# Macaron block on one core: five table leaves of the decode move to GpSimd, raw weights split piece by piece, and the order of the work is written anew

## Chip, cores and metric

One core of a Trainium2 chip. The metric is the device time in microseconds (us) of one launch. The engines are named as the profile names them: PE (TensorE), ACT (ScalarE), DVE (VectorE), POOL (GpSimd) and SP (SyncE, which starts the DMAs here).

## What is computed

The input x has 2048 tokens of C = 256 channels. A feed-forward network with table weights is added at half weight, then RWKV attention and channel mix, then the same network again:

```python
def ffn(x):
    w = lambda idx: lut[idx]
    h = silu(x @ w(gate_idx).T) * (x @ w(up_idx).T)
    return h @ w(down_idx).T
x = x + 0.5 * ffn(layernorm(x))
x = x + rwkv(layernorm(x))
x = x + 0.5 * ffn(layernorm(x))
```

The table lut has 16 entries; gate_idx and up_idx are 688 x 256 and down_idx is 256 x 688. Inside rwkv there is one more layer norm for each half. The first half mixes each token with the one before it three ways, makes k, v and r from the mixes, runs the weighted recurrence over the tokens (running maximum, exponentials, quotient), multiplies with sigmoid(r) and with Wo. The second half, the channel mix, makes relu(ck @ Wck.T) squared times Wcv.T, and multiplies with sigmoid(cr @ Wcr.T).

## The kernel before

The tokens are cut into eight chunks of 256. Every engine has its own program, one block of Python per engine, written out by hand in the order in which it runs; what has to wait for another engine waits on a counting semaphore. Nothing reorders the work, so the order of the calls is the schedule. Products of high precision are made of three products: an operand is cast to a short format (the high half, by ACT: `split_hi`, L733), what is left is a low half (by DVE or POOL), and high x high, low x high and high x low are added up.

**Decode.** The 16-entry table is resolved in nine slices (`ORDER`: gate/up and down weights, the eighth narrower). For a slice, `bit` (DVE, L1150) takes the lowest bit of each index; eight leaves, one for each pair of neighbouring table entries, are base + bit x difference; `take_mask` (L1156) takes the other three bits; `choose` (DVE, L1161, the predicated copy of L1168) picks among eight, four and two leaves; `weight_hi` (ACT, L748) and `weight_lo` (DVE, L1172) make the halves. ACT makes the leaves in `leaves_of` (L736, activation of L743). Slice 0 alone has leaves 3, 2 and 1 from POOL (`first_leaves`, L1680):

```python
for j in (3, 2, 1):
    ins = pool.tensor_scalar(leaves[0][:, j, :], bit0[0][:, 0:W], lutd[:, j:j + 1], lutb[:, 2 * j:2 * j + 1],
                             ALU.mult, ALU.add)
```

Leaves and bits have two buffers, used in turn: a slice's leaves wait for the choices of the slice two before (`v_sel`), its bits for that slice's leaves (`a_leaf`, `g_leaf`). Meanwhile the first feed-forward network of chunks 0 to 3 runs on PE with the slices that are there (`early_transposes`, L424, `early_gate_up`, L434, `early_down`, L453); `early_stats` (DVE, L1178), `early_rsqrt` (POOL, L1689) and `early_normalise` (ACT, L755) make its normalised input, two chunks at a time.

**The late chunks and the main stages.** Stage A is the first network of chunks 4 to 7 (transposes of kind 0, three gate/up products, `down`). Then each chunk passes `time_mix` (L479, three products into bankA, bankB and bankC), the recurrence (`wkv_state`, L1255, `wkv_exps` on ACT, L834, scans, `wkv_sigmoid`, `wkv_reciprocal`, `wkv_ratio` on DVE), `att_out` (L538), `cr` (L544), `ck` in four pieces (L551), `cv` in four (L491), and stage C, the second network (transposes of kind 3). The channel mix's input is made by `channel_dx` (L1360), `cmix_whole` (L1321), `cmk_hi` (ACT, L867) and `cmk_lo` (DVE, L1329). `third` (L1348) and `last` (L1366) are residual sums on DVE. The weights Wck and Wcv arrive raw in six pieces (two of 1024 elements to a partition, four of 512) and are split by `split_late_raws` (ACT, L799) and `split_raws` (POOL, L1699).

Chunks are worked on in an overlapped way: block `it` runs the time mix of chunk it, the channel mix of it-1 and stage C of it-2. Blocks 3 to 6 come from a function `steady(it)` on each engine (PE L564, ACT L902, DVE L1391, POOL L1796); ahead of them and behind, the calls stand one by one.

## Time and profile before

| | |
|---|---|
| median of 3 runs | 429.55 us (429.3 to 429.56) |
| profiled execution | 429.1 us |
| its span, first to last instruction | 427.3 us |
| PE busy | 381.7 us (89%) |
| DVE busy | 323.3 us (76%) |
| ACT busy | 290.0 us (68%) |
| POOL busy | 200.6 us (47%) |
| mean granted clock of PE | 0.976 |

Rows of a timeline give the start in us from the first instruction, the duration in us (of a whole run of equal instructions where the row ends in x2 or more), engine, line, operation and what it makes from what. Brackets name the idle time of that engine just ahead of the row, and the engine and tile whose signal ended it. Durations of neighbouring rows overlap a little, as instructions are pipelined. In the table of windows a row has the stretch, its length, the busy time of PE, of PE's weight load, of DVE, ACT and POOL with their instruction counts, the granted clock as a share of full speed, and the DMA share and rate.

### The profile page before, as it was taken

The page shows a single profiled execution, that of the slowest core. Times are in us where ns is not written, and L with a number is a line of the kernel's source. Part 1 is how long each engine was busy: PE and PEld are TensorE (multiplying, and loading weights), DVE is VectorE, ACT ScalarE, POOL GpSimd, SP SyncE. Part 2 cuts the span into 40 slices and gives each one's busy share as a digit, 9 for nine tenths or more (in the row PEclk, how much of TensorE's full clock was granted, in tenths as well). Part 3 has the DMA queues.
Part 4 walks back from the last instruction along what each step waited for, and adds up shares of the span by engine and source line. Part 5 has one row for each costly group of instructions (what it writes and reads, how often), then busy time and mean ns, then how long its engine had stood idle before and what let it go on. Part 6 is the DMA issues. An engine that isn't in the chain of part 4 may idle for free. (4 is left out here: it accounts for less than half of the span.)

```text
span 427.3 us, 7557 instructions
## 1 busy us (share of the span) xinstructions
PE 381.7 (89%) x2644; PEld 352.4 (82%) x2644; DVE 323.3 (76%) x586; ACT 290.0 (68%) x518; POOL 200.6 (47%) x284
## 2 busy tenths in 40 slices
PE   0259899997993999999999999999999999999986
PEld 0237688687982789999999999999999999999975
DVE  4889997643848679688889979979979988754322
ACT  5999977554799286488397487577677668455423
POOL 5400000166583545646357566575574654745513
PEclk9997999999997699999999999999999999999999
DMA  7900003020000000000000000000000000000000
GB/s 212 302 6 1 2 0 118 7 74 2 2 0 0 2 1 2 2 0 2 0 27 2 2 26 2 1 17 11 1 2 25 2 2 26 2 2 25 2 26 25
DMA packets 10245, 10.21 MB, mean 24 GB/s; under 512 B 1456, under 2 KB 8800, under 8 KB 10208
## 3 DMA queue, kind: packets, MB, share of 16 engines
q1 hardware_dynamic: 10208, 9.74, 7.3%
q8 instruction: 21, 0.34, 0.3%
q14 instruction: 16, 0.13, 0.1%
HBM read 7.64 MB, written 2.10 MB: 23 GB/s over the span
## 5 line engine op out<-in xcount | busy, mean ns | idle before, releaser
L1761 POOL TENSOR_TENSOR hid_lo<-hval,hid_hi 128x512 fp32r<-128x512 f32 x56 | 75.5, 1360 | 47.9 <-ACT hid_hi L733 47.9
L396 PE MATMUL gu<-z_hi,w_gu_hi 128*128 128x256 f32 (+1 forms) x264 | 68.3, 290 | 2.8 <-ACT z_hi L733 2.4
L396 PE MATMUL gu<-z_hi,w_gu_lo 128*128 128x256 f32 (+1 forms) x264 | 65.2, 279 | 0.0
L733 ACT CAST hid_hi<-hval 128x512 fp32r<-128x512 f32 x68 | 41.9, 617 | 29.1 <-DVE hval L1253 15.8
L396 PEld LDWEIGHTS gu<-z_hi,w_gu_hi 128*128 128x128 f32 (+1 forms) x264 | 49.3, 187 | 4.0 <-issue 2.8
L743 ACT ACTIVATE leaf<-bits,lutb,lutd 128x512 f32<-128x512 int32 (+1 forms) x69 | 48.2, 771 | 3.9 <-DVE bits L1154 3.2
L396 PEld LDWEIGHTS gu<-z_hi,w_gu_lo 128*128 128x128 f32 (+1 forms) x264 | 49.3, 187 | 0.3
L1724 POOL TENSOR_TENSOR veps<-mv,eps 128x2 f32<-128x2 f32 x20 | 4.0, 199 | 94.6 <-DVE mv L1229 87.6
L396 PE MATMUL gu<-z_lo,w_gu_hi 128*128 128x256 f32 (+1 forms) x264 | 44.3, 278 | 0.0
L1243 DVE TENSOR_TENSOR hval<-sil,gu 128x512 f32<-128x512 f32 x24 | 16.2, 674 | 26.9 <-ACT sil L878 24.6
L396 PEld LDWEIGHTS gu<-z_lo,w_gu_hi 128*128 128x128 f32 (+1 forms) x264 | 36.4, 187 | 0.1
L878 ACT ACTIVATE sil<-gu 128x512 f32<-128x512 f32 x24 | 14.4, 598 | 28.3 <-PE gu L396 28.2
L1792 POOL TENSOR_TENSOR kv_m<-ex,state 128x512 f32<-128x512 f32 x8 | 9.9, 1242 | 49.7 <-DVE state L1283 49.7
L396 PE MATMUL gu<-cmk_hi,w_ck_hi 128*128 128x256 f32 x128 | 33.0, 291 | 0.0
L396 PE MATMUL gu<-w_down_hi,hid_hi 128*128 128x256 f32 x120 | 31.2, 290 | 1.6 <-ACT w_tail L733 1.6
L396 PE MATMUL gu<-cmk_hi,w_ck_lo 128*128 128x256 f32 x128 | 31.5, 279 | 0.0
L396 PE MATMUL bankC<-w_cv_hi,hid_hi 128*128 128x256 f32 x128 | 31.0, 279 | 0.0
L396 PE MATMUL bankC<-w_cv_lo,hid_hi 128*128 128x256 f32 x128 | 30.8, 277 | 0.0
L396 PE MATMUL gu<-w_down_lo,hid_hi 128*128 128x256 f32 x120 | 30.2, 282 | 0.0
L1310 DVE RECIPROCAL kv_m<-n 128x256 f32<-128x256 f32 x16 | 27.2, 1729 | 0.2
L1253 DVE TENSOR_TENSOR hval<-sil,gu 128x512 f32<-128x512 f32 x32 | 21.1, 673 | 5.9 <-ACT sil L886 5.9
L396 PEld LDWEIGHTS gu<-w_down_hi,hid_hi 128*128 128x128 f32 x120 | 22.9, 191 | 2.1 <-DVE hval L1246 2.1
(199 smaller groups left out, 1137.9 us busy)
## 6 DMA issues: line engine op xcount, KB each, us to landing
out<-xs SPq DMA_DIRECT2D x8, 256.0 KB, 2.1
w_sq<-in_square SPq DMA_DIRECT2D x5, 256.0 KB, 3.5
xs<-in_x SPq DMA_DIRECT2D x2, 512.0 KB, 4.9
xs<-in_x SPq DMA_DIRECT2D x4, 256.0 KB, 5.5
raw_ck<-in_wck SPq DMA_DIRECT2D x2, 512.0 KB, 4.3
raw_cv<-in_wcv SPq DMA_DIRECT2D x4, 256.0 KB, 3.5
idx_gu<-in_gate SPq DMA_DIRECT2D x5, 128.0 KB, 3.8
idx_gu<-in_up SPq DMA_DIRECT2D x5, 128.0 KB, 4.4
```

Source lines behind the costliest of these rows:

```text
L396: mm = pe.matmul(o, l, m, start=first, stop=last, skip_group_check=True)
L733: return act.copy(dst, src)
L743: ins = act.activation(leaves[n % 2][:, j, 0:cols(n)], bit0[n % 2][:, 0:cols(n)], ACT.Identity, bias=lutb[:, 2 * j:2 * j + 1], scale=lutd[ ...
L878: act.activation(sil[:, SLOTS[i]], flat(gate), ACT.Silu).then_inc(a_sil[s], 1)
L1243: dve.tensor_tensor(h, g, flat(up), ALU.mult).then_inc(v_h[s], 1)
L1253: dve.tensor_tensor(hval[:, q], sil[:, q], flat(ck_bank(g)), ALU.mult).then_inc(v_h2, 1)
L1310: dve.reciprocal(kv_m[:, f], n2[:, f]).then_inc(v_rc, 1)
L1724: pool.tensor_tensor(veps[:, k], mv[:, k, :, 1], eps[:, 0:TT], ALU.add).then_inc(g_ve[k], 1)
L1761: pool.tensor_tensor(hid[1][:, hid_pair(tile)], whole, hid[0][:, hid_pair(tile)].bitcast(F32), ALU.subtract).then_inc(lo_of(stage, p, 1)[0 ...
L1792: pool.tensor_tensor(kv_m[:], ex[:, 2], state[:, 2, :, 0:CT], ALU.mult).then_inc(g_d1, 1)
```

## The change

1. POOL makes leaf 1 of slices 1 to 5 as well; ACT makes seven leaves there instead of eight. `first_leaves` becomes `pool_leaves(n, js)`, which waits for the bits of its slice and for the choices two slices back; `bit` and `choose` count POOL's leaves too.
2. The loads of the raw weights count on a semaphore each, and ACT casts a piece at a time; POOL makes the low halves in the same pieces.
3. The calls of PE, ACT, DVE and POOL stand in a new order, in the decode, in the stretch up to the steady blocks, in the steady blocks and at the end.

```diff
+        l_late = [sem(f"l_late{n}") for n in range(KC + KH // 2)]
...
+        POOL_LEAVES = 6
...
-            def split_late_raws():
-                act.wait_ge(l_late, 16 * NRAW)
-                for raw, hi, _ in raws:
+            def split_late_raws(n0, n1):
+                for n in range(n0, n1):
+                    raw, hi, _ = raws[n]
+                    act.wait_ge(l_late[n], 16)
                     split_hi(hi, raw).then_inc(a_raw, 1)
...
-            def first_leaves():
+            def pool_leaves(n, js):
 
                 pool.wait_ge(v_lutd, 1)
-                pool.wait_ge(v_bit, 1)
-                for j in (3, 2, 1):
-                    ins = pool.tensor_scalar(leaves[0][:, j, :], bit0[0][:, 0:W], lutd[:, j:j + 1], lutb[:, 2 * j:2 * j + 1],
-                                             ALU.mult, ALU.add)
+                pool.wait_ge(v_bit, n + 1)
+                need(pool, v_sel, 3 * (n - 1))
+                for j in js:
+                    ins = pool.tensor_scalar(leaves[n % 2][:, j, 0:cols(n)], bit0[n % 2][:, 0:cols(n)], lutd[:, j:j + 1],
+                                             lutb[:, 2 * j:2 * j + 1], ALU.mult, ALU.add)
                 ins.then_inc(g_leaf, 1)
...
-                need(dve, g_leaf, int(n == 2))
+                need(dve, g_leaf, min(n - 1, POOL_LEAVES))
...
-                    dve.wait_ge(g_leaf, 1)
+                    dve.wait_ge(g_leaf, min(n + 1, POOL_LEAVES))
```

Of the new order on DVE, the start of the decode, the steady block and the end:

```diff
             take_mask(0, 0)
-            take_mask(0, 2)
             bit(0)
             early_stats(0)
+            take_mask(0, 2)
             bit(1)
+            early_stats(1)
             take_mask(0, 1)
+            bit(2)
             choose(0, 0)
-            early_stats(1)
             choose(0, 1)
             choose(0, 2)
...
+            take_mask(8, 0)
+            take_mask(8, 2)
             weight_lo(7)
             early_product(4, 0)
-            take_mask(8, 1)
-            take_mask(8, 0)
             choose(8, 0)
             choose(8, 1)
-            take_mask(8, 2)
             choose(8, 2)
...
                 channel_dx(c)
-                last(d)
                 cmix_whole(c, 0)
                 cmix_whole(c, 1)
+                last(d)
                 cmk_lo(c)
...
             cmix_whole(7, 0)
+            third(6)
             cmix_whole(7, 1)
-            third(6)
+            third_stats(6)
             cmk_lo(7)
-            third_stats(6)
```

On ACT, the normalisation of the first late chunk goes from behind the decode to between the last slices' leaves, an exponential on a dummy tile that loads the table (`warm`) from ahead of the first late silu to behind it, and two calls change places behind the first attention output:

```diff
             wkv_exps(1, 0)
             wkv_exps(1, 1)
+            cmk_hi(0)
             sigmoid_exp(1)
...
                 affine(2, c, xn2, v_cy2, a_cy2, a_xn2, "ln2_w", "ln2_b", [(v_cm, upto(2, 1, c))])
+                normalise(3, f, z03_tok, xs[:, f], [(p_t[0], min(a, LATE)), (p_t[3], f)])
                 wkv_exps(b, 0)
-                normalise(3, f, z03_tok, xs[:, f], [(p_t[0], min(a, LATE)), (p_t[3], f)])
                 cmk_hi(c)
```

The order on POOL, from the first leaf on. Before, the three leaves of slice 0 (`leaf`) are followed by the two small chains (mean and inverse deviation, `veps` to `nbias`) of the early chunks:

```order
L1685 TENSOR_SCALAR leaf<-bits,lutd,lutb 128x512 x3
L1691 TENSOR_TENSOR veps<-mv,eps 128x4
L1692 TENSOR_TENSOR nmean<-mv,minus 128x4
L1694 TENSOR_TENSOR rstd<-veps,mhalf 128x4
L1697 TENSOR_TENSOR nbias<-nmean,rstd 128x4
L1691 TENSOR_TENSOR veps<-mv,eps 128x4
```

and with the change:

```order
L1695 TENSOR_SCALAR leaf<-bits,lutd,lutb 128x512 x3
L1701 TENSOR_TENSOR veps<-mv,eps 128x4
L1702 TENSOR_TENSOR nmean<-mv,minus 128x4
L1704 TENSOR_TENSOR rstd<-veps,mhalf 128x4
L1707 TENSOR_TENSOR nbias<-nmean,rstd 128x4
L1695 TENSOR_SCALAR leaf<-bits,lutd,lutb 128x512 x2
L1701 TENSOR_TENSOR veps<-mv,eps 128x4
```

The leaves of slices 1 and 2 stand between the two chains now; those of slices 3 to 5 follow the second chain.

The order on ACT around the casts of the raw weights (`w_ck_hi`, `w_cv_hi`) in stage A. Before:

```order
L733 CAST hid_hi<-hval 128x512
L733 CAST tail_a<-hval 48x256
L733 CAST w_ck_hi<-raw_ck 128x1024 x2
L733 CAST w_cv_hi<-raw_cv 128x512 x4
L733 CAST z_hi<-bankT 128x512
L838 ACTIVATE ex<-ng 128x512
```

and with the change:

```order
L814 ACTIVATE z_tok<-xs,nbias,rstd 128x256 x2
L882 ACTIVATE sil<-gu 128x512
L736 CAST w_cv_hi<-raw_cv 128x512
L884 ACTIVATE sil<-gu 128x256
L885 ACTIVATE sil<-gu 48x256
L736 CAST w_cv_hi<-raw_cv 128x512
L736 CAST hid_hi<-hval 128x512
L736 CAST z_hi<-bankT 128x512
L736 CAST hid_hi<-hval 128x512
L736 CAST tail_a<-hval 48x256
L736 CAST w_cv_hi<-raw_cv 128x512
L842 ACTIVATE ex<-ng 128x512
```

One piece is cast at the end of the decode, one ahead of these rows, three within them and the last behind the sigmoid's exponential; one stands directly ahead of the recurrence's exponentials (`ex`). On PE the gate product A0 of chunk 2, which stood ahead of the second and third time-mix product of chunk 0, stands between them.

The order on PE in a steady block, from the end of `down` (`w_tail`) on. Before:

```order
L402 MATMUL gu<-w_tail,hid_lo 128x256 x4
L402 MATMUL bankB<-mix,w_sq 128x256 x4
L402 MATMUL bankC<-mix,w_sq 128x256 x4
L475 MATMUL bankT<-ident,z_tok 128x128 x4
L396 MATMUL gu<-cmk_hi,w_ck_hi 128x256
```

and with the change:

```order
L405 MATMUL gu<-w_tail,hid_lo 128x256 x4
L478 MATMUL bankT<-ident,z_tok 128x128 x4
L405 MATMUL bankB<-mix,w_sq 128x256 x4
L399 MATMUL gu<-cmk_hi,w_ck_hi 128x256
```

The first channel mix product (`cmk_hi`) comes one time-mix product (`bankC`) sooner; that one follows it. At the block's other end the third `cv` product moves from behind stage C's last gate product to ahead of its second, so that only one `cv` stands ahead of the next block.

## Rows read from the trace of the kernel before

**Rows 1.** Busy time by windows: engines' busy us (instructions), PE clock, DMA, GB/s.

```profile
40.00:50.00 10.00, 8.39 (x38) 6.75 (x37) 9.74 (x16) 10.00 (x16) 0.00 (x0) 1.00 0.00 0
...
130.00:140.00 10.00, 2.68 (x15) 2.21 (x14) 9.43 (x14) 8.61 (x16) 2.50 (x2) 0.67 0.00 0
...
220.00:230.00 10.00, 10.00 (x72) 9.48 (x71) 9.12 (x19) 8.75 (x17) 3.62 (x5) 1.00 0.08 26
```

**Rows 2.** Timelines of ACT and POOL, leaves: start, us, engine, line, operation, count.

```profile
30.88 4.33 ACT L743 ACTIVATE leaf<-bits,lutb,lutd 128x512 f32<-128x512 int32 x6
...
5.99 2.28 POOL L1685 TENSOR_SCALAR leaf<-bits,lutd,lutb 128x512 f32<-128x512 int32 x3 [3.11 <-DVE bits L1154]
```

**Rows 3.** Timeline of DVE in decode, idle time before in brackets.

```profile
9.60 2.44 DVE L1168 COPY_PREDICATED leaf<-bits,leaf 128x2048 f32<-128x2048 int32 x1 [0.21 <-issue]
...
17.21 0.43 DVE L1154 TENSOR_SCALAR bits<-idx_gu 128x512 int32<-128x512 int32 x1 [1.16 <-ACT leaf L743]
...
26.29 2.44 DVE L1168 COPY_PREDICATED leaf<-bits,leaf 128x2048 f32<-128x2048 int32 x1 [1.37 <-ACT leaf L743]
...
35.30 2.52 DVE L1168 COPY_PREDICATED leaf<-bits,leaf 128x2048 f32<-128x2048 int32 x1 [0.59 <-DVE bits L1159]
...
75.05 0.40 DVE L1159 TENSOR_SCALAR z_tok<-idx_d 128x512 int32<-128x512 int32 x1
```

**Rows 4.** DMA issues from 4 to 5.2 us: count, KB, us to landing.

```profile
xs<-in_x SPq DMA_DIRECT2D x1, 512.0 KB, 5.4
```

**Rows 5.** Timeline of PE at the end of decode.

```profile
76.93 0.68 PE L449 MATMUL gu<-z0q_hi,w_gu_hi 128*112 128x512 f32 x2 [0.78 <-ACT w_dr L733]
```

**Rows 6.** Timelines of ACT and PE around the casts and the first attention output.

```profile
114.62 2.00 ACT L733 CAST w_ck_hi<-raw_ck 128x1024 fp32r<-128x1024 f32 x2
...
116.52 2.18 ACT L733 CAST w_cv_hi<-raw_cv 128x512 fp32r<-128x512 f32 x4
...
122.23 1.89 PE L402 MATMUL bankB<-mix,w_sq 128*128 128x256 f32 x8
...
122.62 1.28 ACT L878 ACT_TABLE_LOAD   x1
...
138.54 3.78 PE L402 MATMUL bankA<-w_sq,ng 128*128 128x256 f32 x8 [7.32 <-DVE ng L1314]
```

**Rows 7.** Timeline of PE, two later waits.

```profile
155.79 0.67 PE L402 MATMUL bankC<-w_sq,cmix 128*128 128x256 f32 x2 [0.78 <-ACT er L854]
...
191.48 0.74 PE L396 MATMUL gu<-cmk_lo,w_ck_hi 128*128 128x256 f32 x4 [0.35 <-DVE cmk_lo L1147]
```

**Rows 8.** Timelines of DVE, PE and ACT in the first steady block.

```profile
218.81 1.12 DVE L1363 TENSOR_TENSOR dxc<-xn 128x512 f32<-128x512 f32 x1
...
219.65 1.89 PE L402 MATMUL bankB<-mix,w_sq 128*128 128x256 f32 x8
...
220.58 1.79 DVE L1318 SCALAR_TENSOR_TENSOR cmix<-dxc,par,xn 128x256 f32<-128x256 f32 x4
...
221.37 1.89 PE L402 MATMUL bankC<-mix,w_sq 128*128 128x256 f32 x8
...
222.40 0.62 ACT L733 CAST cmk_hi<-cmix 128x512 fp32r<-128x512 f32 x1 [0.25 <-DVE cmix L1318]
...
223.46 0.37 PE L396 MATMUL gu<-cmk_hi,w_ck_hi 128*128 128x256 f32 x1
```

**Rows 9.** Timelines of DVE, ACT and PE in the last channel mix tile.

```profile
382.24 0.69 DVE L1351 SCALAR_TENSOR_TENSOR th<-th,bankC 128x512 f32<-128x512 f32 x1
...
382.24 0.62 ACT L733 CAST cmk_hi<-cmix 128x512 fp32r<-128x512 f32 x1 [2.47 <-DVE cmix L1318]
...
382.93 0.37 PE L396 MATMUL gu<-cmk_hi,w_ck_hi 128*128 128x256 f32 x1
```

**Rows 10.** Timeline of POOL, a small product beside a choice and alone.

```profile
10.50 1.57 POOL L1697 TENSOR_TENSOR nbias<-nmean,rstd 128x4 f32<-128x4 f32 x1
...
84.42 0.20 POOL L1730 TENSOR_TENSOR nbias<-nmean,rstd 128x2 f32<-128x2 f32 x1
```

More of the change, by code:

```diff
@@ L181, in build @@
         leaves = [leaf0, leaf1]
-        l_par, l_lut, l_sq, l_late = (sem(f"l_{n}") for n in ("par", "lut", "sq", "late"))
+        l_par, l_lut, l_sq = (sem(f"l_{n}") for n in ("par", "lut", "sq"))
+        l_late = [sem(f"l_late{n}") for n in range(KC + KH // 2)]
         l_gu = [sem(f"l_gu{k}") for k in range(KI)]
@@ L653, in _ @@
             ck(0, 1, 1)
-            transposes(0, 3, z03_tok, (v_zl[0], 4))
             ck(0, 2, 1)
             ck(0, 3, 1)
+            transposes(0, 3, z03_tok, (v_zl[0], 4))
             cv(0, 0)
@@ L698, in _ @@
             ck(6, 2, 7)
+            transposes(3, 5, z03_tok, (v_zl[3], 6))
+            cv(6, 0)
+            cv(6, 1)
             ck(6, 3, 7)
-            cv(6, 0)
             gate_up(("C", 0), 5, 7)
-            cv(6, 1)
             att_out(7)
@@ L705, in _ @@
             gate_up(("C", 2), 5, 7)
+            transposes(2, 7, z12_tok, (a_xn2, 8))
             cv(6, 2)
-            transposes(2, 7, z12_tok, (a_xn2, 8))
             cv(6, 3)
@@ L992, in _ @@
             weight_hi(8)
+            split_late_raws(0, 1)
+            early_silu(5, 0)
             down_hi(1)
-            early_silu(5, 0)
             down_hi(2)
-            normalise(0, 0, z03_tok, xs[:, EARLY + 0], [(p_t[0], 0)])
             early_silu(5, 1)
             decay()
-            act.activation(warm[:], mhalf[:, 0:TT], ACT.Exp)
             z_hi(0, 0, 0)
@@ L1002, in _ @@
             silu(("A", 0), 0, -2)
-            normalise(1, 0, z12_tok, xs[:, 0], [(p_t[2], -1)])
+            act.activation(warm[:], mhalf[:, 0:TT], ACT.Exp)
             hidden_hi(("A", 0), 0, [(p1_dn, EARLY * KI), (p_dn[0], 0)])
@@ L1524, in _ @@
             product(("A", 1), 0, -2)
+            product(("A", 2), 0, -2)
             stats_x1(1)
-            product(("A", 2), 0, -2)
             z_low(0, 1)
@@ L1647, in _ @@
             relu_square(6, 3, 7)
+            product(("C", 0), 5, 7)
             second(7)
-            product(("C", 0), 5, 7)
             second_stats(7)
@@ L1830, in _ @@
             hidden_lo(("A", 2), 1)
-            split_raws(0, NRAW)
+            split_raws(2, 3)
+            rsqrt(0, 3)
+            split_raws(3, 4)
+            split_raws(4, 5)
             denominator(0)
+            split_raws(5, 6)
             hidden_lo(("A", 0), 2)
@@ L1865, in _ @@
             steady(6)
+            both(6)
             rsqrt(3, 5)
@@ L1870, in _ @@
             hidden_lo(("M", 2), 6)
-            both(6)
             normed(7)
+            rsqrt(2, 7)
             hidden_lo(("M", 3), 6)
-            rsqrt(2, 7)
             hidden_lo(("C", 0), 5)
@@ L1878, in _ @@
             rsqrt(3, 6)
-            both(7)
             hidden_lo(("M", 0), 7)
@@ L1883, in _ @@
             hidden_lo(("M", 3), 7)
+            both(7)
             hidden_lo(("C", 0), 6)
```

372 lines of the change are left out of this document (191 added, 181 removed).

## Prediction

> **What bounds the kernel now.** I read the table of busy time by windows first, then the timeline of each engine around the places that the change edits, then TensorE's own rows with the idle time before them. In the table [rows 1] the reader is to see three kinds of stretch. While the table weights are decoded (40 to 50 us) ACT is busy for 10.00 of 10 us, DVE for 9.74 and PE for 8.39: ACT is the fullest, but DVE is so close behind that ACT cannot be sped up alone for long. At 130 to 140 us PE is busy for 2.68 of 10 us and its granted clock is 0.67 (a mean between the levels 1.2 and 2.4 GHz): the first time-mix tile holds it up. From 150 us on the table reads like the last row of the group, PE 10.00 of 10 at clock 1.00. In that part a wait on another engine that opens is paid in full, and a wait on DVE, ACT or POOL that shrinks pays nothing unless PE was the one who waited.
>
> **The decode stage.** A leaf costs ACT 0.7 us (six in a row took 4.33, which is 0.72 each with the last one's tail), and POOL 0.76 (2.28/3) [rows 2]. The change takes five leaves of full width from ACT: −5 × 0.7 = −3.5 on ACT's queue. The leaf's other side is DVE's chooser. On DVE I look for what it waits for [rows 3]: a leaf only twice, 1.16 us at 17.21 and 1.37 at 26.29; its own mask (0.59 at 35.30); and near the end it takes the last slice's third mask (75.05) between two choices, 0.4 us on its path to the last weight. So with DVE's work unchanged at most 1.16 + 1.37 + 0.59 + 0.4 = 3.5 can be had. The new order spends some of it. The second batch of statistics now stands ahead of the first choice instead of behind it. The input that it reads was issued at 4.9 us and took 5.4 to land [rows 4], so statistics (before, they filled the time from the end of that choice, 9.60 + 2.44, to the next one; I take 1.7) and two small operations put the first choice near 12.7 instead of 9.60. The statistics' own time only changes places; the other 1.4 us are a wait for the transfer. It is paid out of the 1.16 that DVE waited for a leaf, so slice 1's choices start about when they did, near 18.3: the 1.16 is gone. ACT meets the same wait at its first weight cast, with the time that its leaf has saved. What is left is 1.37 + 0.59 + 0.4 = 2.4, less 0.3, an allowance of mine, because a normalisation on ACT is put ahead of the last leaves: **−2.1**. PE can take it: between 40 and 50 us it idles for 1.6 of 10 us [rows 1], and its last wait of the stage, 0.78 at 76.93 [rows 5], is for that chain's end. Bounds: 0 (DVE gains nothing) to −3.9 (all five leaves and the mask). I take the value near the middle, by DVE's rows rather than ACT's.
>
> The five leaves on POOL lie in time in which POOL has nothing to do; each waits for the bits of its slice and for the choices two slices back. POOL's second small rsqrt now stands behind two leaves, one of which waits for slice 0's last choice (17.0); it ends near 20, and ACT's second normalisation, which wants it, comes later; if that cover went, ACT would wait for the excess.
>
> **The casts of the raw weights.** Before, ACT casts all six pieces in one block, 2.00 + 2.18 us from 114.62, and the recurrence's exponentials, the next gate's silu and the sigmoid stand behind it; the chain through DVE's reciprocal ends at the attention's output product, for which PE waits 7.32 us [rows 6]. Spread over ACT's gaps from the end of decode on, the block could save up to 4.18. But PE's gate product of that chunk now stands behind one more time-mix product (it ended before 122.23, where that time-mix product started), so its silu, which ran behind the table load of 122.62 at 123.9, can come at most about 1.7 sooner, and the exponentials' second half stands behind it. I take **−1.5**, bounds 0 and −4.2. The splits on POOL keep their number; loads on SP keep their order and only count on six semaphores. The idle time of PE before the attention's output stays, and with it the lower clock. In this stretch ACT gets two table loads more (1.28 each [rows 6]), around an exponential warm-up put between two silus; I cost them at nothing, because PE there has three gate products queued and later waits for the weight tail anyway. Without that cover one load would go on the path.
>
> **Behind the attention's output.** The second chunk's sigmoid now has one more cast ahead of it (the channel mix input, some 0.5 us), and PE waits for that sigmoid already, 0.78 at 155.79: **+0.5**. PE's wait of 0.35 at 191.48 goes, as the low half of that input is now made ahead of the scans: **−0.35** [rows 7].
>
> **The steady block, four times.** PE's order becomes: transposes of stage 3, second time-mix product, first channel mix product, third time-mix product. Take the block in which these rows stand [rows 8]; the tile ahead of it ends as all blocks of the change do. PE started the second and third time-mix product 1.72 apart (219.65, 221.37), so it would want the first channel mix product at 223.46 − 1.72 = 221.74. DVE's difference runs from 218.81 to 219.93. Without the final sum between, the four mixes of 1.79 end at 221.7, and ACT's cast (0.62, nearly all of it needed) at about 222.25. So PE waits about **0.5** in each block, +2.0 in all. Bounds per block: 0 (if DVE is earlier by half a microsecond, as it would be if that difference took 0.7, as DVE's other operations of the size do [rows 9]) and 1.3 (the cast as late as before: 222.40 + 0.62 = 223.0). The normalisation of stage 3 is moved ahead of two exponentials on ACT; those are wanted by DVE's scans only after the low half, and hide it.
>
> **The end.** In the last channel mix tile the two operations of the third residual (0.69 and another like it, 1.4) now stand between the two halves of the mix, where they stood behind them, and PE's product at 382.93 follows ACT's cast closely [rows 9]. Before, cast and product were 0.1 apart; the cast moves by 1.4, of which I allow 0.3 for PE's reaching the place later than now, by the waits above: **+1.1**, bounds 0 and 1.4. Other swaps (tail tiles, POOL's order within a block) fall where the engine idles: nothing.
>
> **Sum**: −2.1 − 1.5 + 0.5 − 0.35 + 2.0 + 1.1 = −0.35. Against the profiled execution (429.1; its span of 427.3 and 1.8 us around it) that is 428.75. The median of the runs is 0.45 above the profiled execution, so on the runs' scale I forecast 429.55 − 0.35 = **429.2 us**: no change that a measurement of this kernel can tell (0.2%, that is 0.86 us).
>
> **The port that DVE and POOL share.** The trace of before shows one meeting: POOL's small product at 10.50 took 1.57 us, where the like one at 84.42 took 0.20, and it ended at 12.07, as the choice on DVE ended (9.60 + 2.44 = 12.04); that choice took no longer than later ones (2.44 at 26.29) [rows 3, 10]. So there POOL paid, not DVE, and I put the leaves down at nothing on DVE. The Trainium skill, page "SBUF — State Buffer", section "Who interferes with whom", says that the pair is locked for a whole instruction by whoever came first, and that the other blocks fully; a leaf that starts ahead of a choice would hold up DVE. The row agrees for the case that DVE is first; no row shows the other. By the rule the sum would be that of the third rival.
>
> **Rivals.**
> 1. *The later waits don't open* (no +0.5, +2.0, +1.1): DVE's final sum is out of the way and the chain may be earlier than my block shows. Against it: each wait was worked out from a place where the producer ends after PE's new wish. −2.1 − 1.5 − 0.35 = −3.95: 425.6. Chance 0.22, faster.
> 2. *The channel mix product takes over as the waiting place* (the other side): four blocks at the upper bound 1.3 give 5.2 in place of 2.0: 432.4. It decides from 0.8 us of wait per block on (−0.35 + 4 × 0.3 = +0.85). For it: PE has no slack there. Against: the cast would have to stay as late as when the final sum stood ahead. Chance 0.12, slower.
> 3. *Leaves on POOL hold DVE.* Mechanism: a leaf starts just before the choice that DVE wants and DVE stands still for it. 5 × 0.76 = 3.8, decode gains turn into +1.7: 433.0. For it: DVE is full there. Against: only the leaves of slices 3 and 5 fall ahead of a choice by my timing, and the row shows POOL paying. Chance 0.05, slower.
> 4. *ACT's queue was the limit after all*: decode gives −3.9: 427.4. For it: ACT is as full as DVE. Chance 0.14, faster.
> 5. *Decode gains nothing*, DVE being the bound throughout and the leaves saved being waited away: 431.3. Chance 0.07, slower.
>
> **Numbers.** My forecast has 0.40, of which 0.28 is within 0.2% and 0.06 on each side. Faster 0.06 + 0.22 + 0.14 = 0.42; same 0.28; slower 0.06 + 0.12 + 0.05 + 0.07 = 0.30. Cases of both signs hold most of it; the forecast's own range is 428.2 to 430.4. The range 425.3 to 431.6 takes in rivals 1, 4 and 5 and leaves out 2 and 3 (0.17).
>
> **What would show it.** Right: the last wait of the decode stage (76.93) and all behind it about 2 us sooner; attention output about 3.6 sooner than 138.54 with an idle time before it that is still 6 us or more and a clock near 0.67; in each steady block a new idle time of about 0.5 before the first channel mix product, released by ACT's cast; about 1 us at the last one. Wrong: the attention's output sooner by 6 (then ACT's block was the whole wait), no wait in the steady blocks (rival 1), waits of 1 us there (rival 2), or choices on DVE of over 3 us in decode (rival 3).

## The result, and the profile after

| | before | changed |
|---|---|---|
| median of 14 runs each, same chip | 429.55 us (426.85 to 430.26) | 431.5 us (429.81 to 433.28) |
| ratio, 95% interval | | 1.0059 [1.0037, 1.0082] |
| profiled execution, its span | 429.1, 427.3 | 430.55, 428.8 |
| PE, DVE, ACT, POOL busy | 381.7, 323.3, 290.0, 200.6 | 379.1, 326.9, 288.0, 207.0 |
| mean granted clock | 0.976 | 0.991 |

The change makes the kernel slower by 0.6%, some 2.5 us. The forecast, 429.2 and no change, was wrong; 431.5 lies at the upper end of its range. The executions of each kernel fall in two groups some 2 to 2.5 us apart that go with the mean granted clock (before: some 427.7 at 0.984, 430.0 at 0.976; changed: mostly 430.4 at 0.991, 433 at 0.982 to 0.988), so that a profiled execution can stand on another side of its median than its rival.

The table of busy time by windows, changed kernel; columns as in [rows 1]:

```profile
40.00:50.00 10.00, 9.41 (x41) 7.23 (x40) 9.57 (x15) 8.90 (x14) 0.77 (x1) 1.00 0.01 2
...
130.00:140.00 10.00, 2.41 (x6) 1.96 (x7) 9.32 (x15) 5.94 (x11) 2.60 (x3) 0.72 0.00 0
140.00:150.00 10.00, 9.12 (x55) 7.68 (x54) 6.94 (x17) 6.97 (x12) 7.52 (x13) 0.94 0.01 2
...
220.00:230.00 10.00, 10.00 (x73) 9.56 (x72) 8.50 (x17) 6.11 (x13) 5.85 (x9) 1.00 0.09 29
```

and one window of the kernel before that [rows 1] leave out:

```profile
140.00:150.00 10.00, 9.12 (x35) 7.19 (x33) 5.59 (x15) 2.11 (x5) 6.62 (x13) 0.65 0.01 2
```

ACT is relieved as meant, 8.90 for 10.00 of 10 us in the decode and 5.94 for 8.61 at 130 to 140, and DVE is as full as it was (9.57 for 9.74, 9.32 for 9.43). At 140 to 150 us PE is equally busy in both (9.12), but gets 55 matmuls through instead of 35, at a clock of 0.94 instead of 0.65.

Where the time goes, by the start of the same work on PE in both profiled executions:

| place | before | changed | step | forecast |
|---|---|---|---|---|
| first late gate product (end of decode) | 88.08 | 87.46 | −0.62 | −2.1 |
| first attention output | 138.54 | 137.59 | −0.33 | −1.5 |
| transposes behind it | 148.60 | 145.84 | −1.81 | 0 |
| `cr` of chunk 0, behind the second sigmoid | 155.79 | 153.58 | +0.55 | +0.5 |
| first time-mix product of chunk 3 | 213.41 | 210.79 | −0.41 | −0.35 |
| the same of chunk 7, four blocks on | 346.10 | 345.85 | +2.37 | +2.0 |
| attention output of chunk 7 | 369.10 | 369.32 | +0.47 | 0 |
| last `ck` | 382.93 | 384.98 | +1.83 | +1.1 |
| last late transposes, end of span | 409.56, 427.3 | 411.13, 428.8 | −0.55 | 0 |

The steps add up to +1.5, the difference of the spans. The −1.81 behind the attention output is the clock: eight matmuls took 1.96 us at 142.23 in the changed kernel (below); the same eight took 3.75 in the kernel before:

```profile
143.20 3.75 PE L402 MATMUL bankA<-mix,w_sq 128*128 128x256 f32 x8 [0.88 <-DVE y L1377]
```

It stands in these two executions and need not in others; without it the steps make +3.3. The medians, +1.95, lie between.

PE's timeline of the changed kernel, the waits that the prediction spoke of:

```profile
87.46 0.39 PE L399 MATMUL gu<-z_hi,w_gu_hi 128*128 128x256 f32 x1 [0.68 <-ACT z_hi L736]
...
98.17 0.39 PE L399 MATMUL gu<-w_down_hi,hid_hi 128*128 128x256 f32 x1 [2.07 <-DVE hval L1255]
...
137.59 3.76 PE L405 MATMUL bankA<-w_sq,ng 128*128 128x256 f32 x8 [7.75 <-DVE ng L1323]
...
142.23 1.96 PE L405 MATMUL bankA<-mix,w_sq 128*128 128x256 f32 x8 [0.88 <-DVE y L1386]
...
153.58 1.97 PE L405 MATMUL bankC<-w_sq,cmix 128*128 128x256 f32 x8 [1.28 <-ACT er L858]
...
213.40 0.66 PE L478 MATMUL bankT<-ident,z_tok 128*128 128x128 f32 x4 [0.72 <-ACT z_tok L814]
...
253.71 0.39 PE L399 MATMUL gu<-cmk_hi,w_ck_hi 128*128 128x256 f32 x1 [0.35 <-ACT cmk_hi L736]
...
384.98 0.38 PE L399 MATMUL gu<-cmk_hi,w_ck_hi 128*128 128x256 f32 x1 [1.46 <-ACT cmk_hi L736]
```

Seven microseconds of waiting ahead of the attention output are still there (7.75, [rows 6]: 7.32). The wait for the second sigmoid went from 0.78 [rows 7] to 1.28. In the first steady block PE waits 0.72 for stage C's normalised input, in the other three 0.35 for the cast of the channel mix input (the row at 253.71; 0.35 and 0.36 in the two blocks behind), where it waited for nothing [rows 8]. At the end it waits 1.46 for that cast, where cast and product were 0.1 apart [rows 9].

### The profile page after: what moved, and what is told of

The parts are those of the page before. It is cut to its first block and busy times, and to the rows that moved or that the text cites. A ratio compares the mean times of both kernels' runs of the same rounds, so it can differ in the third digit from the quotient of the medians.

```text
span 428.8 us, 7558 instructions
## 1 busy us (share of the span) xinstructions
PE 379.1 (88%) x2644; PEld 349.8 (82%) x2644; DVE 326.9 (76%) x586; ACT 288.0 (67%) x515; POOL 207.0 (48%) x289
## 3 DMA queue, kind: packets, MB, share of 16 engines
q1 hardware_dynamic: 10208, 9.74, 7.2%
## 5 line engine op out<-in xcount | busy, mean ns | idle before, releaser
L1771 POOL TENSOR_TENSOR hid_lo<-hval,hid_hi 128x512 fp32r<-128x512 f32 x56 | 72.8, 1310 | 59.1 <-ACT hid_hi L736 59.0
L746 ACT ACTIVATE leaf<-bits,lutb,lutd 128x512 f32<-128x512 int32 (+1 forms) x64 | 45.0, 772 | 4.0 <-DVE bits L1163 3.3
L1734 POOL TENSOR_TENSOR veps<-mv,eps 128x2 f32<-128x2 f32 x20 | 5.5, 276 | 56.7 <-DVE mv L1238 56.6
L399 PEld LDWEIGHTS gu<-cmk_hi,w_ck_hi 128*128 128x128 f32 x128 | 24.0, 188 | 4.8 <-ACT cmk_hi L736 3.9
```

Source lines behind the costliest of these rows:

```text
L399: mm = pe.matmul(o, l, m, start=first, stop=last, skip_group_check=True)
L746: ins = act.activation(leaves[n % 2][:, j, 0:cols(n)], bit0[n % 2][:, 0:cols(n)], ACT.Identity, bias=lutb[:, 2 * j:2 * j + 1], scale=lutd[ ...
L1734: pool.tensor_tensor(veps[:, k], mv[:, k, :, 1], eps[:, 0:TT], ALU.add).then_inc(g_ve[k], 1)
L1771: pool.tensor_tensor(hid[1][:, hid_pair(tile)], whole, hid[0][:, hid_pair(tile)].bitcast(F32), ALU.subtract).then_inc(lo_of(stage, p, 1)[0 ...
```

## The experiments

The theory was that the leaves gain, and that the new order gives it back: in the decode by a late start, later by the waits in the steady blocks, at the end and around the sigmoid. The rivals were that the leaves themselves cost DVE time, that ACT's casts still hold up the attention output, and that the clock alone separates the kernels. Each ratio is to the kernel before, run in the same session.

### Leaves back on ACT, new order kept (e1)

```diff
-        POOL_LEAVES = 6
+        POOL_LEAVES = 1
...
-            leaves_of(1, (0,))
+            leaves_of(1, (1, 0))
...
-            pool_leaves(1, (1,))
-            pool_leaves(2, (1,))
```

and the same for the other slices.

> The changed kernel with leaf 1 of slices 1 to 5 on ACT again (GpSimd makes leaves for slice 0 alone), all else as changed. Theory D (DVE's choices bound the decode, ACT's saved time is waited away): within 0.8 us of the changed kernel, the last weight of the decode (PE's last wait, 76.3 us in the changed kernel) moves by less than 0.7. Theory A (ACT was the bound and the leaves gained, the new order lost it again): 2 to 3.5 us slower than the changed kernel. Theory L (leaves on GpSimd lock DVE's port): 1 us or more faster.

Measured: 434.27 us, 1.0125 [1.0093, 1.0157]. The intervals of this kernel and of the changed one do not meet, so by the medians the leaves gain in the new order: 0.66% between the ratios, 2.8 us. The profiles say less. The first late gate product came at 89.70, against 87.46, but the changed kernel was seen at up to 89.29 (e10, below), and that execution, which like this one has a low clock at 100 to 104 us (0.57; here 0.63), has a span of 432.0 us against 431.8 here. So how much is the leaves' own in the new order is not settled.

### Leaves alone, old order kept (e2)

The kernel before, with the diff of `pool_leaves` as it stands in the change, `leaves_of(n, (0,))` for n = 1 to 5, and on POOL

```diff
-            first_leaves()
+            pool_leaves(0, (3, 2, 1))
             early_rsqrt(0)
+            pool_leaves(1, (1,))
             early_rsqrt(1)
+            pool_leaves(2, (1,))
+            pool_leaves(3, (1,))
+            pool_leaves(4, (1,))
+            pool_leaves(5, (1,))
```

> The kernel before with nothing but the five leaves moved to GpSimd. Theory D: within 1 us of the kernel before (at most the 2.5 us that DVE waits for leaves, less what DVE then waits for otherwise); ACT's idle time in the decode grows by about 3. Theory A: 2.5 to 3.5 us faster. Theory L: slower.

Measured: 426.97 us, 0.9963 [0.9941, 0.9985], **faster than both kernels**. So part 1 of the change is a gain of 0.4%, and everything else in it costs 1.0%. The profiled execution is 2.2 us shorter than the one before; 0.6 of that is there at the decode's end, and 1.7 comes at 143 to 147 us, where the low clock of the kernel before lasts longer. Among executions of like mean clock (0.975 to 0.980) five of this kernel took 427.9 to 429.1 us and eleven of the kernel before 429.4 to 430.8, so about 1 us does not hang on the clock. PE's, DVE's and POOL's timelines of this kernel:

```profile
87.50 0.39 PE L398 MATMUL gu<-z_hi,w_gu_hi 128*128 128x256 f32 x1 [0.68 <-ACT z_hi L735]
...
25.58 2.49 DVE L1170 COPY_PREDICATED leaf<-bits,leaf 128x2048 f32<-128x2048 int32 x1 [0.70 <-ACT leaf L745]
...
34.08 3.02 DVE L1170 COPY_PREDICATED leaf<-bits,leaf 128x2048 f32<-128x2048 int32 x1
...
17.64 3.43 POOL L1688 TENSOR_SCALAR leaf<-bits,lutd,lutb 128x512 f32<-128x512 int32 x1
...
24.78 0.77 POOL L1688 TENSOR_SCALAR leaf<-bits,lutd,lutb 128x512 f32<-128x512 int32 x1 [3.71 <-DVE leaf L1170]
33.61 1.08 POOL L1688 TENSOR_SCALAR leaf<-bits,lutd,lutb 128x512 f32<-128x512 int32 x1 [8.06 <-DVE leaf L1170]
```

The wait of 1.37 for a leaf [rows 3] is 0.70, the 0.59 is gone, and the choice behind them starts at 34.08 for 35.30. But that choice takes 3.02 for 2.52: POOL's leaf had begun 0.5 before it, at 33.61. The one after slice 4's first takes 1.65 for 1.33, and of the 1.22 that slice 3 was ahead, slice 5 has 0.59 left (49.24 for 49.83). The decode ends at 87.50, as in the changed kernel. Against this profile, whose granted clock is low in nearly the same stretch (135 to 142 us; 134 to 141.5 in the changed kernel), the changed kernel is level at the decode's end, −0.4 at the attention output, +2.0 at the time mix of chunk 7, +4.3 at the last `ck` and +3.7 at the end. That is the whole difference of the two profiled executions (430.55 − 426.89 = 3.66), and it lies behind 210 us.

### First channel mix product behind the third time-mix product (e3)

```diff
                 time_mix(b, 1)
-                ck(c, 0, it)
                 time_mix(b, 2)
+                ck(c, 0, it)
```

> The changed kernel with the first channel mix product of the steady blocks behind the third time-mix product again (the transposes of stage 3 stay in front). If the wait of 0.35 us on ACT's cast in blocks 4 to 6 is a plain loss: it goes, and the time falls by about 1.1 us, each block's period from 33.68 to about 33.3. If the loss per block (0.55) is not that wait but something that the other edits of the block bring: the period stays above 33.5 and the time falls by less than 0.4.

Measured: 432.1 us, 1.007 [1.0042, 1.0097], no gain in the time. In the profile the three waits of 0.35 are gone, and their blocks take 33.0 to 33.1 us, as they did before. The first block keeps its wait for the normalised input (0.73) and its 34.0 us. The four take 133.2 us, against 135.1 in the changed kernel and 132.7 before. So three of the four parts of the step of +2.37 are this call's place, and the first block's +0.71 is not. But the same profile has a stretch at the end that the changed kernel's has not, as the table by windows shows, of this kernel:

```profile
412.00:416.00 4.00, 4.00 (x23) 4.00 (x22) 0.79 (x2) 0.00 (x0) 0.00 (x0) 0.57 0.21 69
```

and of the changed one:

```profile
412.00:416.00 4.00, 3.45 (x30) 3.48 (x31) 1.29 (x2) 0.86 (x2) 0.00 (x0) 1.00 0.20 66
```

At 0.57 of the clock PE is busy for all of 4 us and does 23 matmuls instead of 30; against the changed kernel it loses 1.6 us there.

### Third residual behind the second half of the mix, at the end (e4)

```diff
             cmix_whole(7, 0)
-            third(6)
             cmix_whole(7, 1)
-            third_stats(6)
+            third(6)
             cmk_lo(7)
+            third_stats(6)
```

> The changed kernel with the third residual of the chunk before last behind the whole channel mix input of the last chunk again. If that residual is what the last channel mix product waits for: its wait of 1.46 us shrinks to 0.1 or less and the time falls by 1.2 to 1.5 us. If the input itself is late (its own transposes or mean), the wait stays over 0.8 and the time falls by less than 0.6.

Measured: 430.93 us, 1.0043 [1.002, 1.0066]: 0.7 us less than the changed kernel by the ratios, but the intervals overlap. PE's timeline:

```profile
382.58 0.39 PE L399 MATMUL gu<-cmk_hi,w_ck_hi 128*128 128x256 f32 x1
```

The wait of 1.46 is gone, and the product comes 2.0 us sooner against the blocks ahead of it. Here too the clock is low near the end (0.62 at 410 to 414.5 us).

### Warm-up exponential ahead of the first late silu (e5)

```diff
             decay()
+            act.activation(warm[:], mhalf[:, 0:TT], ACT.Exp)
             z_hi(0, 0, 0)
...
             silu(("A", 0), 0, -2)
-            act.activation(warm[:], mhalf[:, 0:TT], ACT.Exp)
```

> The changed kernel with the table-loading exponential ahead of the first late silu again, as before. If the two table loads more are what PE's wait of 2.07 us at the first down product consists of: the second silu comes 1.3 to 2.6 us sooner, the wait shrinks to under 0.8, and the first attention output comes about 1.3 us sooner. If DVE and GpSimd limit that place: the wait stays over 1.5 and the attention output moves by less than 0.4.

Measured: 432.89 us, 1.0097 [1.0067, 1.0128]. PE's first `down` product waits 1.63 for DVE instead of 2.07 (before: 1.59), and the attention output follows the decode's end by 49.6 us instead of 50.1. So a table load between the silus was not quite hidden, as I had costed it; 0.44 us at that wait is its price, and the runs' time does not show it.

### All three put back (e6)

The edits of e3, e4 and e5 together.

> The changed kernel with three edits undone at once: the exponential, the first channel mix product of the steady blocks behind the third time-mix product, the third residual behind the last mix. If the waits add up: no wait on the channel mix cast is left, blocks 3 to 6 take 33.1 us each, and the kernel is 3 to 4.5 us faster than the changed one, at or below the kernel before. If what one saves another stage loses again (through the clock or a later wait): less than 2 us faster.

Measured: 430.23 us (426.55 to 432.98), 1.0028 [0.9999, 1.0056]. The three together take the ratio from 1.0059 half of the way back; the four blocks take 133.3 us and no `ck` waits for the cast any more. The three executions at a clock of 0.991 took 426.55, 426.98 and 428.16, five of the changed kernel at that clock 429.81 to 432.3. Those are of another session, whose runs of before had a median 1.65 higher, so it is a hint that the orders put back are worth 2 us or more where the clock is alike, and no more.

### The decode's order put back, leaves still on POOL (e7)

The calls of PE, ACT, DVE and POOL up to the end of the decode as they stood before; on DVE for instance

```diff
             bit(1)
-            early_stats(1)
             take_mask(0, 1)
-            bit(2)
             choose(0, 0)
+            early_stats(1)
             choose(0, 1)
```

> The changed kernel with the decode in the order of before (leaves still on GpSimd, its second small chain ahead of slice 2's leaf); all behind the decode as changed. Theory A (the leaves gain about 2 us, the new order of the decode loses them): the decode ends 1 to 2 us sooner than in the changed kernel. Theory D (DVE bounds the decode in either order): it ends within 0.5 us of the changed kernel.

Measured: 433.47 us, 1.0106 [1.0076, 1.0135]. The first late gate product came at 87.21, within 0.3 of the changed kernel's, and PE's clock was low in 30.5 to 38 us again (0.54), as it was in the kernel before (0.54). So with the leaves on POOL the decode's new order gains nothing over the old one: both end it within 0.3 us in these two executions, and the new order is seen later than that (e10, below).

### The exponentials ahead of the silu (e8 on e2, e9 on the changed kernel)

In both on ACT, which also saves two table loads,

```diff
             wkv_exps(0, 0)
-            silu(("A", 0), 2, 0)
             wkv_exps(0, 1)
+            silu(("A", 0), 2, 0)
```

and on DVE that chunk's product behind the second half of the scans.

> The kernel before with the five leaves on GpSimd and one more edit: ACT makes both halves of the first chunk's exponentials ahead of the first gate silu of the third late chunk (two table loads fewer), DVE's product of that gate behind the first scans. If ACT's table loads and silu on the chain are what the first attention output waits for: the output comes 2 to 2.5 us sooner than with the leaves alone (138.0), PE's idle time there falls from 7.3 to about 5, and the kernel is 1.5 to 3 us faster than with the leaves alone (426.97). If DVE's reciprocals or the gate product limit it: less than 0.7 sooner.

Measured: 427.36 us, 0.996 [0.9935, 0.9986], faster than both kernels, not to be told from e2. The attention output came at 137.24, 0.75 sooner than in e2, with the wait ahead of it down from 7.34 to 6.46: about a third of what I had expected.

> The changed kernel with the same edit. If the silu, which waits 1.75 us for PE there, is what kept the spread casts from paying: the first attention output comes 2.5 to 3.5 us sooner than 137.6 (the wait and two table loads go), and the kernel is 2 to 3.5 us faster than the changed one at the same clock. If the casts never stood in the way of that chain: under 1 us sooner.

Measured: 432.32 us, 1.0078 [1.0048, 1.0109]; the attention output is 0.9 sooner (wait 6.85 for 7.75), the time is not: between 141 and 146 us, where the granted clock stays at about half for some 3 us longer, the profiled execution falls from 0.90 ahead of the changed kernel's to 0.84 behind it. In the changed kernel no cast holds these exponentials up any more: they start 2.8 us sooner than before, at 116.27 for 119.08, behind a wait of 0.46 for DVE; the output came 0.95 sooner. In e9 the second half of them starts 3.6 us sooner still (119.69 for 123.33). ACT's and DVE's timelines show what sets the wait then, of the changed kernel:

```profile
127.41 1.28 ACT L882 ACT_TABLE_LOAD   x1
128.71 0.60 ACT L882 ACTIVATE sil<-gu 128x512 f32<-128x512 f32 x1
```

and of e9:

```profile
127.80 0.60 ACT L882 ACTIVATE sil<-gu 128x512 f32<-128x512 f32 x1 [3.40 <-PE gu L399]
...
129.63 0.69 DVE L1350 TENSOR_TENSOR dx<-xn 128x512 f32<-128x512 f32 x1 [0.51 <-ACT xn L828]
```

In the changed kernel the silu of that chunk's second gate product comes directly behind a table load, so there ACT's queue sets it. In e9 it comes 0.91 sooner and waits 3.40 for PE's own product. Behind it stand ACT's `xn`, for which DVE waits 0.51, and then 7.0 us of DVE's work without a wait, up to the input of the attention output. So with the exponentials out of the way PE waits, by way of ACT and DVE, for its own gate product; no run moved that product.

### The changed kernel once more (e10), and the early inputs first (e12)

> The changed kernel once more, for the place of PE's lower clock. If its two groups of times (430.4 and 432.9) are one more stretch at 1.2 GHz: an execution near 432.9 has a stretch of about 3.4 or 7 us more at half clock than the one near 430.4, in a place where PE is busy, and the waits are the same; one near 430.4 has the one stretch at 134 to 141 us.

Measured: 433.77 us, 3.2 more than the profiled execution above, with the same waits. It differs in two places. The first is the decode, PE's timeline:

```profile
22.66 2.05 PE L452 MATMUL gu<-z0q_hi,w_gu_hi 128*128 128x512 f32 x4 [5.78 <-ACT z0q_hi L736]
24.50 1.91 PE L452 MATMUL gu<-z0q_lo,w_gu_hi 128*128 128x512 f32 x4
26.21 1.91 PE L452 MATMUL gu<-z0q_hi,w_gu_lo 128*128 128x512 f32 x4
...
89.29 0.39 PE L399 MATMUL gu<-z_hi,w_gu_hi 128*128 128x256 f32 x1 [0.67 <-ACT z_hi L736]
```

In the profiled execution above the same three groups took 2.05, 1.63 and 1.10, so the full pace came back within them; here it came only behind them. The decode ended 1.8 us later: 0.5 of that was there ahead of these rows (22.66 for 22.14; DVE's second statistics, which wait for the input's transfer, start at 11.00 for 10.50), and the other 1.3 came behind the first group. The second is a stretch at 100 to 104 us with a granted clock of 0.57, where the other execution had 1.00; it makes another 1.3 (1.8 behind at 98 us, 3.1 at 105). Of the seven profiles that have the change's decode, three end it at 88.27 to 89.29 (e3, e6 and this one) and four at 87.17 to 87.48.

PE idles 5.8 us ahead of those rows, since ACT casts the early input `z0q_hi` behind the first leaves of slice 2. For e12 that cast was put directly behind the first weight's:

```diff
             weight_hi(0)
-            leaves_of(2, (7, 6))
             early_z_hi(0)
-            leaves_of(2, (5, 4))
             early_z_hi(1)
+            leaves_of(2, (7, 6))
+            leaves_of(2, (5, 4))
```

> The changed kernel with ACT's two input casts directly behind the first weight cast, ahead of four leaves of slice 2. PE's idle time ahead of its first gate product falls from 5.6 to about 3 us. If that idle time is what makes PE run the first product at half pace, for 3 us in one group of executions and for 6 in the other: the product is over by about 25.5 in all, the decode ends near 87 in all, and the median falls to the lower group's 430.4 or below. If the leaves put off there are what the decode is bound by: the decode ends 1 us or more later, 432 or more.

Measured: 432.48 us, 1.01 [1.0068, 1.0133]. PE's timeline:

```profile
18.93 2.04 PE L452 MATMUL gu<-z0q_hi,w_gu_hi 128*128 128x512 f32 x4 [2.01 <-ACT z0q_hi L736]
22.62 2.08 PE L452 MATMUL gu<-z0q_lo,w_gu_hi 128*128 128x512 f32 x4 [1.64 <-DVE z0q_lo L1156]
24.49 1.91 PE L452 MATMUL gu<-z0q_hi,w_gu_lo 128*128 128x512 f32 x4
```

The idle time fell to 2.01, and the matmuls still ran at the slow pace until about 26; the decode ended at 87.73, no sooner. That theory fell.

### A best version that was none (e11)

e8 with three orders taken from the change: slice 8's third mask early, the low half of the second channel mix input ahead of the scans, a tail cast ahead of a silu.

```diff
+            take_mask(8, 2)
             choose(8, 0)
...
-            wkv_scans(2, 0)
             cmk_lo(1)
+            wkv_scans(2, 0)
...
-            silu(("C", 1), 7, 9)
             hidden_hi(("C", 0), 7, [(p_dn[1], 7)])
+            silu(("C", 1), 7, 9)
```

> The kernel before with the five leaves on GpSimd, the exponentials' halves together, and three small pieces of the new order: the last slice's third mask ahead of its choices, the low half of the second chunk's channel mix input ahead of the scans, the first cast of the last tile ahead of the second silu. If each removes the wait that the trace shows at its place (0.44 on DVE, 0.35 and up to 0.75 on PE): 0.5 to 1.5 us faster than the kernel without them (427.36), at the same clock. If the clock or another producer takes it: within 0.5.

Measured: 429.61 us, 1.0011 [0.9987, 1.0035]: the gain of e8 is gone. PE's timeline has a wait that e8 has not,

```profile
201.98 0.39 PE L398 MATMUL gu<-z_hi,w_gu_hi 128*128 128x256 f32 x1 [1.27 <-DVE hval L1255]
```

while the 0.34 for `cmk_lo` that e8 still has is gone, and the clock was low at 410 to 414 us. That the move of `cmk_lo` makes the new wait, by delaying DVE, is likely, but it was not tried alone.

## Why the prediction was wrong

**The two gains were oversized; that is the failure.** −2.1 and −1.5 were forecast and −0.62 and −0.33 came.

*The step "what is left is 1.37 + 0.59 + 0.4".* I took DVE's waits for leaves and masks as its gain. One of them I read wrongly: the row at 35.30 puts its 0.59 down to the mask, but that mask had been done all this time, and ACT's six leaves end at 35.21 (30.88 + 4.33 [rows 2]), 0.09 ahead of the choice. So it was one more wait for ACT's leaves. And these waits lie ahead of 36 us; behind them DVE is full up to 65, as the tables by windows show, of the kernel before:

```profile
36.00:65.00 29.00, 27.39 (x119) 22.49 (x118) 28.40 (x44) 26.29 (x44) 1.75 (x4) 0.97 0.00 1
```

and of the changed one:

```profile
36.00:65.00 29.00, 26.00 (x112) 20.64 (x112) 28.36 (x41) 26.57 (x44) 4.86 (x5) 1.00 0.00 1
```

DVE has 0.6 of 29 us to spare there in both, so that little can be won within it. DVE's timeline in the changed kernel, the statistics and the first choice of slices 0 to 3 and 8, with what delays them:

```profile
10.50 1.40 DVE L1190 BATCH_NORM_STATS2 st<-xs 128x6 f32<-128x256 f32 x4 [1.00 <-DMA xs<-in_x]
...
12.87 2.44 DVE L1177 COPY_PREDICATED leaf<-bits,leaf 128x2048 f32<-128x2048 int32 x1
...
18.25 0.82 DVE L1156 TENSOR_TENSOR w_gu_lo<-leaf,w_gu_hi 128x512 fp32r<-128x512 f32 x1 [0.38 <-ACT w_gu_hi L736]
18.99 2.44 DVE L1177 COPY_PREDICATED leaf<-bits,leaf 128x2048 f32<-128x2048 int32 x1
...
26.00 2.47 DVE L1177 COPY_PREDICATED leaf<-bits,leaf 128x2048 f32<-128x2048 int32 x1
...
35.54 0.43 DVE L1163 TENSOR_SCALAR bits<-idx_d 128x512 int32<-128x512 int32 x1 [0.94 <-issue]
35.89 2.50 DVE L1177 COPY_PREDICATED leaf<-bits,leaf 128x2048 f32<-128x2048 int32 x1
...
70.88 2.47 DVE L1177 COPY_PREDICATED leaf<-bits,leaf 128x2048 f32<-128x2048 int32 x1 [0.78 <-ACT leaf L746]
```

The first choice starts at 12.87 (forecast: near 12.7) after a wait of 1.00 for the transfer. Slice 1's starts at 18.99, not 18.3, because the first weight's low half now stands ahead of it and waits for ACT. Slice 2's is 0.29 sooner than before (26.00 for 26.29 [rows 3]), slice 3's 0.59 later (35.89 for 35.30), behind a pause of 0.94 that the profile puts down to issue, and slice 8's 0.34 sooner (70.88 for 71.22) in spite of a wait of 0.78 for ACT's last leaf. ACT's and POOL's timelines show what lies behind both:

```profile
27.02 0.58 ACT L736 CAST z0q_hi<-bankB 128x512 fp32r<-128x512 f32 x1 [0.93 <-PE bankB L434]
...
31.82 3.63 ACT L746 ACTIVATE leaf<-bits,lutb,lutd 128x512 f32<-128x512 int32 x5
...
60.47 1.09 ACT L814 ACTIVATE z_tok<-xs,nbias,rstd 128x256 f32<-128x256 f32 x2 [0.71 <-POOL nbias L1740]
...
58.07 2.36 POOL L1740 TENSOR_TENSOR nbias<-nmean,rstd 128x2 f32<-128x2 f32 x1
```

The operation behind the pause (`bits`, 35.54) takes a buffer that ACT's leaves of slice 3 still read, and these end at 35.45, later than before (35.21) although they are one fewer: ACT had waited 0.93 for PE's transposes, which stand behind the slow matmuls near 22 us. In e2, with the old order, they end at 33.83. The last leaf of slice 8 is late on ACT too: the normalisation that the change puts ahead of it waits 0.71 for POOL, whose small product took 2.36 beside a choice (57.95), and takes 1.09 itself. My allowance for this was 0.3; DVE's wait of 0.78 is more than twice that. That call was not moved alone, so that the 0.78 would come back without it is argued from the rows.

The last choice of all then is 0.63 sooner (74.86 for 75.49); the moved mask, 0.4 [rows 3], accounts for the 0.29 between. So the two stalls that I counted, 1.37 and 0.59, gave back 0.3 at the last slice. In the old order (e2, e7) they gave back more at first, 1.22 at slice 3 in e2, and POOL's leaves took half of it, as below. There too slice 8's choice starts within 0.1 of the end of ACT's leaves (70.64 for 70.56 in e2, 71.22 for 71.13 in the kernel before), and DVE's own mask is done within 0.05 of them: relieving one of the two engines alone wins little there.

*The step "casts of the raw weights −1.5".* The casts are off the exponentials, which start 2.8 us sooner. But the silu behind them waits for its gate product, as feared, and PE's and ACT's timelines show it: the silu is at 122.84,

```profile
122.84 0.60 ACT L882 ACTIVATE sil<-gu 128x512 f32<-128x512 f32 x1 [1.75 <-PE gu L399]
```

against 123.9 before: 1.1 sooner instead of the 1.7 that I had called the most. And the exponentials were the limit for less than 1 us: e8 and e9 took that silu out of their way altogether and moved the output by only 0.75 and 0.9, up to where PE's own second gate product sets it.

*The warm-up "at nothing"* cost PE 0.48 at the first `down` product (2.07 for 1.59); e5 gives 0.44 of it back. It lies within the step from the decode to the attention output.

**The waits behind 150 us came close to the forecast.** Sigmoid: +0.5 against a wait 0.50 longer. The low half's 0.35: gone from its place, with a wait of 0.23 for DVE at 193.89 in its stead. Steady blocks: +0.5 each against +0.71, +0.57, +0.54 and +0.55. For the last three e3 shows that the place of the first channel mix product makes them. In the first block the wait is for the normalised input of stage C (0.72), whose transposes now stand ahead of the second time-mix product; the sum had no such wait, and that the block fits it all the same is luck. DVE's and ACT's timelines in the second block:

```profile
249.83 1.46 DVE L1372 TENSOR_TENSOR dxc<-xn 128x512 f32<-128x512 f32 x1
251.33 1.67 DVE L1327 SCALAR_TENSOR_TENSOR cmix<-dxc,par,xn 128x256 f32<-128x256 f32 x4
...
253.03 0.62 ACT L736 CAST cmk_hi<-cmix 128x512 fp32r<-128x512 f32 x1 [0.23 <-DVE cmix L1327]
```

The difference `dxc` took 1.46 here, longer than the 1.12 of [rows 8], while POOL ran a sum of 1.29 from 249.45. At the end the term was too small: +1.83 against +1.1, outside its bounds (0 and 1.4). DVE's and ACT's timelines there:

```profile
382.07 0.69 DVE L1360 SCALAR_TENSOR_TENSOR th<-th,bankC 128x512 f32<-128x512 f32 x1
382.80 0.69 DVE L1363 SCALAR_TENSOR_TENSOR xs<-th,xs 128x512 f32<-128x512 f32 x1
383.40 0.87 DVE L1327 SCALAR_TENSOR_TENSOR cmix<-dxc,par,xn 128x256 f32<-128x256 f32 x2
...
384.31 0.62 ACT L736 CAST cmk_hi<-cmix 128x512 fp32r<-128x512 f32 x1 [3.92 <-DVE cmix L1327]
```

The two operations stand ahead of the second half of the mix as said, and the cast starts at 384.31 for 382.24 [rows 9], 2.07 later; e4 takes the wait away. The allowance of 0.3 for PE being late had no ground: the wait of 1.46 is paid whole.

**The port of DVE and POOL.** I put the leaves down at nothing on DVE, from a row in which POOL paid. The runs show both directions. In e2 the leaf at 17.64, with DVE's masks running and a choice next (18.19, 2.43), took 3.43 where 0.77 is its time alone; a leaf that had begun at 33.61 made the choice at 34.08 take 3.02 instead of 2.52. In the changed kernel it is the same (a mask of 0.70 instead of 0.42 beside the leaf at 33.55, a choice of 2.76 instead of 2.44 beside the one at 41.57), and on a larger scale in stage A, where POOL's wide low halves are in progress as DVE starts, POOL's and DVE's timelines:

```profile
103.73 2.43 POOL L1713 TENSOR_TENSOR w_ck_lo<-raw_ck,w_ck_hi 128x1024 fp32r<-128x1024 f32 x1
...
104.37 2.34 DVE L1350 TENSOR_TENSOR dx<-xn 128x512 f32<-128x512 f32 x1
```

DVE's difference took 2.34 us, against 0.66 for it in the kernel before. The Trainium skill, page "SBUF — State Buffer", section "Who interferes with whom", says that where the two contend, whichever issued first keeps the other out for its whole instruction; the rows agree, for both engines as the first. The third rival had its mechanism right and its price wrong: 0.6 us for the leaves in the changed kernel (0.28 + 0.32, the 0.28 ahead of the pause of 0.94 and so for nothing) and 0.8 in e2 (0.50 + 0.32) instead of 3.8.

**What the sum left out is the clock.** Nothing in it let the granted clock move. In the profiled execution the low stretch around the attention output is shorter than before, which gives the 1.81 us; others lose 1.3 us at 100 to 104 us (e10) or 1.6 to 1.8 at 410 to 416 (e3, e4, e6), and e9 1.7 at 141 to 146, where its clock stays low for longer than the changed kernel's. Such a stretch makes 1.3 of the 3.2 us between two executions of the changed kernel (e10), and they are the likely reason, seen in e3, e4 and e9, that edits that took a wait away (e3, e4, e5, e9) did not move the medians by what they saved. What brings one about or away was not found: e12 took an idle time away and the slow pace stayed.

By the runs: the leaves are worth −0.37% where nothing else is changed; splits and orders together cost 1.0%, of which the three calls put back in e6 are about 0.3% by the medians (the intervals overlap). The rest of it isn't settled between the orders that were not tried alone (the sigmoid's, POOL's) and the clock. Of the rivals the fifth, *decode gains nothing* at 431.3 with a chance of 0.07, came nearest, but by the number alone: the decode gained 0.62, the attention output and the end fell short of their terms by 1.17 and 0.73, and the clock gave 1.81 back. The fourth fell with its −3.9; that ACT's leaves still release slices 3 and 8 in the changed kernel is its mechanism all the same, as ACT now waits for PE (0.93, 0.28 and 0.82, for 1.38 before) and for POOL (0.71). The first and the second fell, as the waits opened at 0.35 to 0.72 each.

## What to carry to other kernels

Take work off the engine that is fullest without writing the order anew: the leaves alone made the kernel faster, and what came with them made it slower, in part by calls that let a full PE ask sooner for what DVE and ACT finish no sooner. Count as a gain only what the last instruction of a chain wins, not each stall within it: a lead won early was lost again here where the engine was full, shared a port or came to a second engine that was just as late. When the releaser that a row names has long been done, look for another that ended just ahead of the row. And look at the granted clock of both profiles stretch by stretch before a difference is put down to the edit.

## What the runs showed of the hardware

- Two executions of one kernel, with the same instructions and the same waits, were 3.2 us apart (430.55 and 433.77): 0.5 of it was there ahead of the first gate product, 1.3 came with the pace of three groups of matmuls near 22 to 28 us, 1.3 with a stretch at 0.57 of the clock at 100 to 104 us.
- The slow pace near 22 us (2.05 us for four matmuls of 128x512 that take 1.10 a little later) stands in a window whose granted clock reads 1.00. The rows don't say what it is.
- DVE and POOL hold each other up by whole instructions, in either direction: 3.43 us for a leaf of 0.77, 2.34 for a difference of 0.66.
